# Macaron layer (MoE, attention, MoE): one broadcast reciprocal for the softmax sums, and the first batch's value latents projected between the first two up projections

**Trace summary.** One profiled execution on the slowest core, in us unless ns is written; L12 is line 12 of the kernel. 1 busy time (PEld: TensorE's weight loads), 2 busy tenths in 40 slices (PEclk: granted clock), 3 DMA queues, 4 the chain that ended last, 5 costly groups with the idle time before them and its releaser, 6 DMA issues.

```text
span 2343.5 us, 46238 instructions
## 1 busy us (share of the span) xinstructions
PE 2190.0 (93%) x16254; PEld 1588.6 (68%) x16254; DVE 1593.6 (68%) x3152; ACT 1549.5 (66%) x3729; POOL 1711.0 (73%) x1698
## 2 busy tenths in 40 slices
PE   4489689999999999999999999999999999997697
PEld 4389556666666666666666666666666666665696
DVE  7556356777777777777777777777777776765464
ACT  4223267777777777777777777778777878775232
POOL 5736467878787878787878787878787878775355
PEclk9999889999999999999999999999999999999799
DMA  8355212111212121212121212121212121211242
GB/s 265 124 179 170 74 55 63 51 55 47 64 46 64 46 64 46 64 46 64 48 64 50 62 51 64 46 69 42 68 42 69 42 68 42 64 44 39 102 150 84
DMA packets 99061, 169.72 MB, mean 72 GB/s; under 512 B 17296, under 2 KB 35088, under 8 KB 98512
## 3 DMA queue, kind: packets, MB, share of 16 engines
q1 hardware_dynamic: 88592, 143.54, 19.1%
q0 software_dynamic: 10240, 23.22, 2.8%
HBM read 36.38 MB, written 47.48 MB: 36 GB/s over the span
## 4 chain that ended last, share of the span: by engine, by line
PE 81%; POOL 3%; DVE 2%; ACT 1%; issue 1%; DMA 1%; SPq 0%; DVEq 0%; ACTq 0%; POOLq 0%
PE ps L961 19%; PE ps L946 19%; PE ps L933 18%; PE ps L918 7%; PE ps L982 5%; PE ps L974 3%; PE ps L855 3%; PE ps L840 2%; POOL ql L518 1%; PE ps L896 1%; PE ps L882 1%; PE ps L798 1%; ACT probs L673 0%; PE ps L825 0%; PE ps L791 0%
## 5 line engine op out<-in xcount | busy, mean ns | idle before, releaser
L1312 DVE TENSOR_REDUCE negmax<-ps 128x2 f32<-128x1024 f32 x512 | 614.0, 1220 | 238.3 <-PE ps L933 236.7
L673 ACT ACTIVATE probs<-ps,negmax 128x512 f32<-128x512 f32 x1024 | 696.6, 688 | 84.7 <-DVE negmax L1312 82.5
L946 PE MATMUL ps<-ident,probs 128*128 128x128 f32 x4096 | 542.2, 276 | 4.3 <-DVE x L1345 1.8
L946 PEld LDWEIGHTS ps<-ident,probs 128*128 128x128 f32 x4096 | 460.1, 141 | 95.3 <-ACT arena L681 50.4
L503 POOL TENSOR_TENSOR qk<-rope_t,rope 128x512 f32<-128x512 f32 x255 | 326.5, 1283 | 257.5 <-ACT rope_t L659 236.1
L961 PE MATMUL ps<-arena,ckv 128*64 128x256 f32 x4096 | 498.6, 386 | 0.9 <-DVE arena L1319 0.9
L1319 DVE COPY arena<-ps 128x512 f32<-128x512 f32 x512 | 352.7, 689 | 96.8 <-PE ps L946 96.4
L961 PEld LDWEIGHTS ps<-arena,ckv 128*64 128x64 f32 x4096 | 271.6, 137 | 154.4 <-issue 42.6
L518 POOL TENSOR_TENSOR ql<-qk,qh 128x512 fp32r<-128x512 f32 x255 | 328.0, 1307 | 51.2 <-ACT qh L666 50.6
L681 ACT COPY arena<-ps 128x512 f32<-128x512 f32 x512 | 303.3, 592 | 76.7 <-PE ps L946 76.7
L513 POOL TENSOR_TENSOR qk<-qk,rope_t 128x512 f32<-128x512 f32 x255 | 325.9, 1278 | 36.9 <-POOL rope_t L508 0.5
(11 more groups left out here) (146 smaller groups left out, 2733.0 us busy)
## 6 DMA issues: line engine op xcount, KB each, us to landing
rope_t<-rope_t SPq DMA_DIRECT2D x512, 128.0 KB, 2.0
stack<-parts SPq DMA_DIRECT2D x60, 256.0 KB, 4.0
slot_rows<-zeros SPq DMA_DIRECT2D x8, 1290.0 KB, 8.4
arena<-slot_rows SPq DMA_DIRECT2D x16, 516.0 KB, 5.2
slot_rows<-zeros SPq DMA_DIRECT2D x1, 5200.0 KB, 21.1
arena<-slot_rows SPq DMA_DIRECT2D x16, 260.0 KB, 3.9
expert_rows<-zeros SPq DMA_DIRECT2D x16, 256.0 KB, 2.9
w1s<-in_w SPq DMA_DIRECT2D x16, 256.0 KB, 3.6
```

What stands on the lines that cost most here:

```text
L673: act.activation(probs[:, v % 2 * 2 + h, :], ps[:, S_BANK + v % 2 * 2 + h, :], ACT.Exp, bias=negmax[:, v % 2, h:h + 1], accum_out=den[:, p ...
L946: last = pe.transpose(ps[:, T_BANK + h, c * P:(c + 1) * P], probs[:, v % 2 * 2 + h, c * P:(c + 1) * P], ident[:, :])
L1312: nc.vector.tensor_reduce(negmax[:, v % 2, :], ps[:, S_BANK + v % 2 * 2:S_BANK + v % 2 * 2 + 2, :], AX, ALU.max, negate=True).then_inc(a_m ...
```

**Old kernel.**

- median of 3 runs: 2345.71 us
- profiled execution: its time: 2345.44 us
- profiled execution: span: 2343.5 us
- mean granted TensorE clock: 0.982 of full speed
- TensorE busy: 2190.0 us, 93%
- GpSimd busy: 1711.0 us, 73%
- VectorE busy: 1593.6 us, 68%
- ScalarE busy: 1549.5 us, 66%
- chain that ended last: TensorE 81%, GpSimd 3%, VectorE 2%, ScalarE 1%

**Computes.**

```python
def _L0_attn_ref(x, ...):
    h = (x - mu) * rsqrt(var + LN_EPS) * ln_scale + ln_bias
    c_q = h @ w_down_q.T                      # latents, 64 wide
    c_kv = h @ w_down_kv.T
    q = (c_q @ w_up_q.T).reshape(b, s, H, DH).transpose(0, 2, 1, 3)
    k = (c_kv @ w_up_k.T).reshape(b, s, H, DH).transpose(0, 2, 1, 3)
    v = (c_kv @ w_up_v.T).reshape(b, s, H, DH).transpose(0, 2, 1, 3)
    q, k = rope(q), rope(k)
    attn = softmax(einsum('bhqd,bhkd->bhqk', q, k) * scale)
    out = einsum('bhqk,bhkd->bhqd', attn, v)
    return out.transpose(0, 2, 1, 3).reshape(b, s, H * DH) @ w_out.T + residual

x = x + 0.5 * _L0_ffn_ref(_layernorm(x), ...)
x = x + _L0_attn_ref(_layernorm(x), ...)
x = x + 0.5 * _L0_ffn_ref(_layernorm(x), ...)
```

**Modification.** The two copies that spread the reciprocals and the reciprocal of eight elements become one reciprocal whose input is read with a stride of zero over 64 columns and whose output is `rdx` itself; the buffer `rden` and a semaphore go. At the attention's start TensorE runs the values' projection of the first batch between the first two up projections, and ScalarE normalises for the residual (`l_norm`) after the copies of the latents and takes the raw first half between that and the copy of the value latents.

```diff
-        rden = sb("rden", [P, 2, GT])
...
-        a_recip = sem("a_recip")
...
             l_norm_again(0)
-            l_norm(0)
             l_hT_out(0, S_BANK)
             for z in range(2):
                 act.wait_ge(l_mm, z + 1)
                 act.copy(stack[:, z, 0, :], ps[:, S_BANK + 1 + z, :]).then_inc(l_part, 1)
+            l_norm(0)
+            raw(0, 0)
             l_out_v(0, S_BANK + 3)
-            for z in range(2):
-                raw(0, z)
+            raw(0, 1)
...
             l_down_twice(S_BANK + 1)
-            l_down_v(0, S_BANK + 3)
-            pe.wait_ge(l_ckv, 1)
             pe.wait_ge(s_wr, 1)
...
-            for z in range(2):
-                up(0, z)
+            up(0, 0)
+            l_down_v(0, S_BANK + 3)
+            up(0, 1)
+            pe.wait_ge(l_ckv, 1)
             for n in range(STEPS):
                 pair(n)
...
             def recip(n, par):
 
                 dve.wait_ge(a_exp, n * 8 + 8)
-                nc.vector.reciprocal(rden[:, :, :], den[:, par, :, :]).then_inc(a_recip, 1)
-                dve.wait_ge(a_recip, n + 1)
                 if n >= 1:
 
                     dve.wait_ge(a_bc, n)
-                for h in range(2):
-                    last = nc.vector.tensor_copy(
-                        rdx[:, :, h * LAT:(h + 1) * LAT],
-                        rden[:, h, :].rearrange("p (v o) -> p v o", o=1).to_broadcast([P, GT, LAT]))
-                last.then_inc(a_rden, 1)
+                nc.vector.reciprocal(
+                    rdx[:, :, :].rearrange("p v (h r) -> p h v r", r=LAT),
+                    den[:, par, :, :].rearrange("p h (v o) -> p h v o", o=1).to_broadcast([P, 2, GT, LAT])
+                ).then_inc(a_rden, 1)
```

**Predicted.** The prediction took almost always busy TensorE, and the waits that make it late, as the bound in 127 attention steps: 2345.7 us + 248 of stalls - 2 at the start = 2592 us, range 2420 to 2720.

**After the run.** The kernel now needs 14.3% more time.

The changed kernel takes 2681.67 us (median of 4 runs, 2679.71 to 2681.95) against 2346.34 us for the kernel before beside it: a ratio of 1.1429, 95% interval 1.1409 to 1.1449. It is 335 us slower. In the profiled execution the span went from 2343.5 to 2680.1 us and the mean granted TensorE clock from 0.982 to 0.948.

The account below looks back on a forecast made before the run.

Parts of the forecast that it names:

- the sum: Whole kernel: 2345.7 us before, plus 248 us of TensorE waiting in the attention steps, less 2 at the start: 2592 us.
- the upper end: Whole kernel: 2720 us, the slowest time in the stated range, for a reciprocal of about 8 ns an element.
- The reciprocal's price: VectorE in each attention step: 512 elements at 6.4 ns each with almost no fixed part; 3.4 us taken as likeliest.
- The other estimate: VectorE's reciprocal in each attention step: 3.75 ns an element from the pair of small reciprocals, 2.1 us for 512.
- The slack and the wait: Attention steps: sums 2.6 us later, 0.65 us absorbed before TensorE's transposes, 1.95 us stalling it; 127 times, 248 us.
- the step shown: One attention step before the change: VectorE's reciprocals and copies from 1171.07 to 1171.88 us, TensorE's transposes at 1172.57.
- The order at the start: Attention's start: values' projection no longer ahead of the first up projection, normalisation ahead of ScalarE's first copy; 1.7 us gained once.
- The ends of the range: Whole kernel: 2420 us at 3.75 ns an element, 0.7 us a step, to 2720 us at about 8 ns.

**Why the direction was right and the time 90 us short.**

The kernel became 335 us slower because the reciprocal over 512 elements takes 3.34 us where a reciprocal of eight and two copies had taken 0.86 us, and TensorE, which in a step goes from the scores straight to the transposes of these sums, stood still for 1.9 us a step in 127 steps; behind 57 of these waits TensorE's clock was also halved for a while. The prediction said the first and forecast 2592 us; 2681.67 us were measured. The step that failed is that the sum ended at the waiting: it left out what standing still does to TensorE's clock, some 92 us. That the time still lay inside the stated range, 2420 to 2720 us, is luck: the upper end was meant for a division of about 8 ns an element, and it measured 6.25.

- **The reciprocal's price.** The forecast took 3.4 us for 512 elements from the small instructions of the kernel before (193 ns for eight elements, 142 for a scaling of four, so about 6.4 ns each). It measured 3344 ns, and 1743 ns when the width was halved: 6.25 ns an element and some 143 ns for the instruction. That the scaling's 142 ns would stand for the fixed part was a guess, and a lucky one. The other estimate that the same rows allowed, 3.75 ns from the two reciprocals of eight and four elements (193 and 178 ns), was far off: with differences of 15 ns between instructions of under 200 ns, a slope can't be had.
- **It is the division.** With a copy of the same operands in its place the instruction took 762 ns and the kernel 2345.29 us, as fast as before. The Trainium skill, "Vector Engine (DVE) Microarchitecture Reference", section 3.2, says that the reciprocal is a chain of repeated divide steps which takes up the whole pipeline; that agrees with 6.25 ns an element here, against 1.5 for the copy in the mean (762 / 512).
- **The slack and the wait.** The forecast let the sums come 2.6 us later, 0.65 us of it vanish in TensorE's slack (the time between the copies' end and the transposes) and 1.95 us remain. TensorE waited 1.91 us in the mean in 127 steps, 242 us in total. That this came so near is in part luck, as two readings behind it were off and nearly cancelled. The copies of the step shown ended at 1171.93 us and not at 1171.88, where the next instruction starts, so the old work took 0.86 us and the delay was 2.48 us; and of the 0.64 us up to the transposes TensorE needs some 0.15 us to start, as it does behind the wide reciprocal, so about 0.5 us were slack: 2.48 - 0.49 = 1.99 us. Behind the wait almost nothing gave the time back: the 70 steps whose clock stayed full were 1.90 us longer than before, and with TensorE kept busy during the wait all steps were 1.85 us longer, 235 us against the forecast's 248.
- **The clock, left out.** Behind 57 of the 127 waits TensorE's clock fell to half, 1.2 instead of 2.4 GHz (a granted share of 0.52 in the 2 us behind one of them; 0.57 to 0.65 over 4 us of each of these 57 steps, 1.00 in the other 70), and the matmuls took longer: eight transposes 1.75 us instead of 1.04. Those 57 steps were 3.52 us longer than before and the other 70 only 1.90, so the clock cost 1.62 us in each of the 57, 92 us together. Its sign on the page is TensorE's busy time, which rose from 2190.0 to 2285.7 us with the same number of matmuls. It is shown by the run in which TensorE did 14 idle transposes while it waited: 2582.67 us, 99 us less, with a granted clock of 1.00 behind the sums in every step (some 6 us of the 99 are an earlier start of the transposes behind the sums). The Trainium skill, "TensorE: Matmul & The Clock Gate", part 1, says that the clock has two states, full and half, and that idle time leads to the half; the rows here show these two, but of waits of the same 1.9 us only 57 of 127 led to the half.
- **The order at the start.** The forecast saw 1.7 us gained by projecting the first batch's values between the first two up projections. With this alone changed, the start was 1.92 us shorter in the trace (15.65 us instead of 17.57 from the normalised input to the first scores) and the kernel took 2346.06 us, 0.9997 of the time before (0.9988 to 1.0007): right, and too small to be seen in the time.
- **The ends of the range.** They are wider than their own terms: 0.7 us a step give 2345.7 + 89 - 2 = 2433 us and not 2420, and 8 ns for each of 512 elements give 2680 to 2697 us and not 2720, without or with 143 ns for the instruction. By its own terms the upper end lies about where the measured time does.

Together, by the steps of the changed kernel against those before: 127 times 1.90 us of waiting, 242 us, and 57 times 1.62 us of clock, 92 us, make 334 us, of 337 us by which the span grew. The kernel in which TensorE is kept busy splits the same 334 us into 235 and 99, as its transposes also start a little earlier.

**What to carry to other kernels.**

Divide first, on the few elements, and spread afterwards with copies: two instructions fewer are no gain if the one that is left runs an expensive operation on 64 copies of the same value. An engine at 68% busy can still end the critical path if another engine, busy at 93%, waits for its one result; the time between that result and its use (here 0.64 us, less some 0.15 us for the start) is what an instruction there may grow. When a forecast makes TensorE stand still again and again, reckon the clock as well as the wait: here it added some 92 us to 242.

**What the runs showed of the hardware that was not expected.**

- Waits of TensorE of the same length, 1.9 us in the mean, were followed by the half clock in 57 steps and by the full one in 70; with a reciprocal of half the width, where TensorE waited 1.1 us, the clock stayed at 1.00 in all 127 steps. What tells the 57 from the 70 no run here shows.
- TensorE took up its work 0.06 us after the awaited instruction's end when it had been kept busy, and 0.15 us after it when it had stood still.
- VectorE's copies into the spread sums had no steady time, and the traces show what went with it: GpSimd. With a copy in the wide reciprocal's place, 111 of 128 copies of 512 elements began while a 128x512 instruction of GpSimd was running; they took 691 to 1098 ns, and each ended 0.28 to 0.30 us after that instruction's end. The other 17 took 416 to 428 ns. One of the 111, which ends at 1171.51 us, 0.29 us after GpSimd's instruction:

```profile
1169.93 1.29 POOL L501 TENSOR_TENSOR qk<-rope_t,rope 128x512 f32<-128x512 f32 x1 [2.60 <-ACT rope_t L657]
...
1170.71 0.80 DVE L1326 COPY rdx<-den 128x512 f32<-128x512 f32 x1
```

- The wide reciprocals were not lengthened so: 111 of the 128 in the changed kernel began beside such an instruction too, and they took 3341 to 3347 ns, the others 3341 to 3354. No run changed GpSimd's work, so for the copies this is a reading of the traces and not an experiment.
